# Expert rows loaded for all nodes at once, in both layers, and eight norm row buffers in place of four

### What is the reference?

```python
# layer 0: x + shared + routed, each node has its two best experts
routed = jnp.einsum('bsed,bse->bsd', priv, mask)
...
# graph mean block, on the normed x
x = x + _L1_gnn_ref(_layernorm(x, axis=-1), ...)
    agg = jax.ops.segment_sum(x[nbr], dst, num_segments=n)
    return x @ W1.T + b1 + mean @ W2.T + b2
...
# layer 1
sel = jnp.take_along_axis(expert_out, topk_idx[:, :, :, None], axis=2)
moe = jnp.sum(topk_w[..., None] * sel, axis=2)
y = x + moe
return (y - mu) / jnp.sqrt(var + EPS) * gamma + beta
```

### What does the change do?

`picked` holds 25 tiles in place of 6 (`PICKS`), and in layer 1 `y` holds 25 in place of 20. So the waits of SyncE for a free place (`pair_added`, `y_free`) go. In layer 0 all 25 loads are issued first, then the weights of the mean block, then the normed rows' writes; before, the weights came first, and the loads and the writes took turns. In layer 1 the `y` loads run eight tiles ahead of the `picked` loads, and the output is written behind all loads. Two tiles share one semaphore, which also counts the `y` loads in layer 1. `n_rows` has 8 buffers, four of them taken from `means`. On VectorE, the turning of the mean block's weights moves from the front of `mean_vector` to a point behind the statistics of the third group.

```diff
@@ -114,7 +114,7 @@
     NC = ceil_div(NI, CI)
     RING, LAG = 12, 6
     FB = 6
-    PICKS, OUTS, BEHIND, YS, NR = 6, 4, 7, 20, 4
+    OUTS, BEHIND, NR = 4, 7, 8
     GROUPS = [range(0, 6), range(6, 12), range(12, 17), range(17, 21), range(21, 24), range(24, NT)]
     NGR = len(GROUPS)
     HOOK = 2
@@ -1431,8 +1431,11 @@
         assert arena.used <= (arena.words if layer == 0 else w2_next_at)
         assert route_end <= (now_at if layer == 0 else arena.used)
         arena.used = base if layer == 0 else w2_next_at
-        m.picked = arena.take(PICKS, 2, D)
-        m.y = arena.take(YS, D)
+        m.picked = arena.take(NT, 2, D)
+        if layer == 1:
+            arena.used = 0
+            m.y = arena.take(NT, D)
+            assert arena.used <= base
         return m
 
 
@@ -1443,9 +1446,9 @@
     sums = arena.take(NT, D + 2)
     wT = arena.take(2, K, D)
     b12 = arena.take(2, D)
-    n_rows = arena.take(4, D)
+    n_rows = arena.take(NR, D)
     n_T = arena.take(2, K * P)
-    means = arena.take(4, D)
+    means = n_rows[:, 4:8, :]
     r_cnt = arena.take(NT)
     w2_next_at = arena.words - EX[1] * (FF[1] // P) * D
     W2_HALF = EX[1] // 2
@@ -1500,7 +1503,9 @@
     hid_ready = sem("expert_hidden_ready")
     second_psum = sem("expert_output_product")
     tout_ready = sem("expert_output_ready")
-    picked_landed, picked_landed_from = local_landed + x_landed, local_counts + [16, 16, 32]
+    picked_landed = local_landed + x_landed + table_landed + [stream_written]
+    picked_landed_from = local_counts + [16, 16, 32] + [table_value(1, max(range(i, NT, FB))) for i in range(FB)]
+    picked_landed_from.append(16 * (NIC + 2))
     pair_scaled = sem("expert_rows_scaled")
     pair_summed = sem("expert_rows_summed")
     pair_added = sem("expert_rows_added")
@@ -1515,8 +1520,9 @@
         return layer * ceil_div(NT - j % slots, slots) + j // slots + 1
 
     def wait_picked(engine, layer, j):
-        s = j % PICKS
-        engine.wait_ge(picked_landed[s], picked_landed_from[s] + 16 * slot_count(layer, j, PICKS))
+
+        s = j // 2
+        engine.wait_ge(picked_landed[s], picked_landed_from[s] + 16 * len(PAIRS[s]) * (1 if layer == 0 else 3))
 
     def wait_tile_out(engine, layer, q):
         s = q % OUTS
@@ -1610,10 +1616,8 @@
         if j == 0:
             for i in range(NTILES[layer] - OUTS, NTILES[layer]):
                 wait_tile_out(q, layer, i)
-        if j >= PICKS:
-            q.wait_ge(pair_added, layer * NT + j - PICKS + 1)
         rows = pair_rows[layer][1:SPARE_ROWS, :].rearrange("(k t p) d -> t p k d", k=2, p=P)
-        q.dma_start(m.picked[0:n, j % PICKS, :, :], rows[j, 0:n, :, :]).then_inc(picked_landed[j % PICKS], 16)
+        q.dma_start(m.picked[0:n, j, :, :], rows[j, 0:n, :, :]).then_inc(picked_landed[j // 2], 16)
 
 
     def experts_gpsimd(g, layer):
@@ -1663,7 +1667,7 @@
                 gamma_gpsimd(g, j)
 
     def pairs_gpsimd(g, layer, j):
-        rows = spaces[layer].picked[:, j % PICKS, :, :]
+        rows = spaces[layer].picked[:, j, :, :]
         g.wait_ge(pair_scaled, layer * NT + j + 1)
         g.tensor_tensor(rows[:, 0, :], rows[:, 0, :], rows[:, 1, :], ALU.add).then_inc(pair_summed, 1)
 
@@ -1738,7 +1742,7 @@
         for j in range(NT + 1):
             if j < NT:
                 wait_picked(a, layer, j)
-                rows = m.picked[:, j % PICKS, :, :]
+                rows = m.picked[:, j, :, :]
                 for k in range(2):
                     o = a.activation(rows[:, k, :], rows[:, k, :], ACT.Copy, scale=m.pair_w[:, k, j:j + 1])
                 o.then_inc(pair_scaled, 1)
@@ -2143,6 +2147,8 @@
     norm_row = sem("mean_row_normed")
     n_gathered, n_gathered_from = gathered[0:4], counts[0:4]
     norm_landed = [sem(f"norm_rows_landed{i}") for i in range(4)]
+    norm_landed += [firsts_landed, rows_landed, lanes_landed, local_rows_landed]
+    norm_landed_from = [0] * 4 + [16, 16 * 4, 16 * CI, 16]
     own_row = sem("own_row_normed")
     mean_row = sem("mean_row_ready")
     turned_psum = sem("mean_rows_turned")
@@ -2153,24 +2159,25 @@
     n_sums_done = sem("neighbour_sums_added")
     x_graph_value = {j: 2 * NT + j + 1 for j in range(NT)}
 
+    def wait_norm_written(engine, j):
+        engine.wait_ge(norm_landed[j % NR], norm_landed_from[j % NR] + 16 * (j // NR + 1))
+
     def n_value(g):
         return n_gathered_from[g % 4] + 16 * sum(group(i) for i in range(g % 4, g + 1, 4))
 
     def mean_sync(q):
         q.wait_ge(second_psum, qi(0, NTILES[0] - 1))
         sorted_back_sync(q)
+        for j in range(NT):
+            pairs_sync(q, 0, j)
         for n, name in ((0, "L1_gnn_W1"), (1, "L1_gnn_W2")):
             q.dma_start(wa[:, n, :, :], dr[name].rearrange("(o p) i -> p o i", p=P)).then_inc(mean_w_landed, 16)
         for n, name in ((0, "L1_gnn_b1"), (1, "L1_gnn_b2")):
             q.dma_start(b12[:, n, :], dr[name].partition_broadcast(P)).then_inc(mean_w_landed, 16)
-        for i in range(NT + 2 * PICKS):
-            if i < NT:
-                pairs_sync(q, 0, i)
-            if i >= 2 * PICKS:
-                j = i - 2 * PICKS
-                n = rows_of(j)
-                q.wait_ge(norm_row, j + 1)
-                q.dma_start(norm_table[j * P:j * P + n, :], n_rows[0:n, j % NR, :]).then_inc(norm_landed[j % 4], 16)
+        for j in range(NT):
+            n = rows_of(j)
+            q.wait_ge(norm_row, j + 1)
+            q.dma_start(norm_table[j * P:j * P + n, :], n_rows[0:n, j % NR, :]).then_inc(norm_landed[j % NR], 16)
         for n, name in ((0, "L1_ffn_gamma"), (1, "L1_ffn_beta")):
             q.dma_start(gamma_beta[:, n, :], dr[name].partition_broadcast(P)).then_inc(shared_landed, 16)
         for e in range(EX[1]):
@@ -2180,8 +2187,8 @@
         w2_next_sync(q, range(W2_HALF, EX[1]))
 
     def mean_gpsimd(g_):
-        for j in range(NT - 4, NT):
-            g_.wait_ge(norm_landed[j % 4], 16 * slot_count(0, j, 4))
+        for j in range(NT - NR, NT):
+            wait_norm_written(g_, j)
         g_.wait_ge(sd_ready, 1)
         g_.wait_ge(ring_ones, 2)
         for g in range(NG):
@@ -2261,10 +2268,8 @@
         m, nodes = spaces[layer], GROUPS[n]
         for j in list(nodes) + [None]:
             if j is not None:
-                if layer == 1:
-                    v.wait_ge(y_landed[j % 4], y_value(j))
                 v.wait_ge(pair_summed, layer * NT + j + 1)
-                v.tensor_tensor(row(j), row(j), m.picked[:, j % PICKS, 0, :], ALU.add).then_inc(pair_added, 1)
+                v.tensor_tensor(row(j), row(j), m.picked[:, j, 0, :], ALU.add).then_inc(pair_added, 1)
             i = nodes[-1] if j is None else j - 1
             if i >= nodes[0]:
                 v.wait_ge(pair_added, layer * NT + i + 1)
@@ -2282,13 +2287,15 @@
         vo(v.reciprocal(rstd[:, part], rstd[:, part]))
         vo.wait()
 
-    def mean_vector(v):
+    def mean_weights_vector(v):
         v.wait_ge(mean_w_landed, 64)
         v.tensor_tensor(b12[:, 0, :], b12[:, 0, :], b12[:, 1, :], ALU.add).then_inc(b12_ready, 1)
         for n in range(2):
             v.wait_ge(wT_psum, 4 * (n + 1))
             v.tensor_copy(wT[:, n, :, :].rearrange("p i o -> p (i o)"),
                           bank[4 + n][:, 0:K * D]).then_inc(wT_ready, 1)
+
+    def mean_vector(v):
         v.wait_ge(sorted_row_landed, 64)
         vo(v.tensor_scalar(s_loc, sorted_value, -1.0, None, ALU.add))
         vo.wait()
@@ -2305,11 +2312,13 @@
         for n in range(NGR + 1):
             if n < NGR:
                 group_stats(v, 0, n, lambda j: x[:, j, :])
+            if n == 2:
+                mean_weights_vector(v)
             if n:
                 group_root(v, 0, n - 1)
                 for j in GROUPS[n - 1]:
                     if j >= NR:
-                        v.wait_ge(norm_landed[j % 4], 16 * slot_count(0, j - NR, 4))
+                        wait_norm_written(v, j - NR)
                     ln_row(v, n_rows[:, j % NR, :], j).then_inc(norm_row, 1)
         v.wait_ge(ring_ones, 2)
         sums_flat = sums.rearrange("p a b -> p (a b)")
@@ -2324,7 +2333,7 @@
                 j = g // 2
                 if g % 2 == 0:
                     if j < 4:
-                        v.wait_ge(norm_landed[j % 4], 16 * slot_count(0, max(o for o in range(NT) if o % 4 == j), 4))
+                        wait_norm_written(v, max(range(j, NT, NR)))
                     else:
                         v.wait_ge(turned_psum, 2 * (j - 3))
                     ln_row(v, n_rows[:, j % 4, :], j).then_inc(own_row, 1)
@@ -2364,11 +2373,6 @@
 
 
     beta_added = sem("beta_added")
-    y_landed, y_landed_from = norm_landed, [16 * ceil_div(NT - i, 4) for i in range(4)]
-
-    def y_value(j):
-        return y_landed_from[j % 4] + 16 * (j // 4 + 1)
-
     y_free = sem("last_rows_added")
     scaled_in = sem("last_rows_scaled")
     scaled = sem("last_rows_times_gamma")
@@ -2380,47 +2384,43 @@
```

(30 more changed lines are left out.)

### Where does the old version spend its time?

How to read it: one execution, slowest core, us unless ns; L and a number is a source line. 1 busy time by engine, 2 the same in 40 slices (tenths; PEclk the granted TensorE clock), 3 DMA queues, 4 the chain that set the end, 5 groups by cost and what they waited for, 6 DMA issues and landing times.

```text
span 3022.1 us, 39670 instructions
## 1 busy us (share of the span) xinstructions
PE 2173.5 (72%) x10562; PEld 1723.5 (57%) x10562; DVE 1742.8 (58%) x4161; ACT 1107.1 (37%) x2947; POOL 2004.9 (66%) x1998
## 2 busy tenths in 40 slices
PE   5377767774777777788999888916666655749990
PEld 3255555553555555577889788804444443649980
DVE  6768988784677777873322222254554444563337
ACT  1486556652656665533233222330000000213333
POOL 2777767723777777777777777637777777027655
PEclk9677877787777777888999999957887767759995
DMA  5454455533555555314311111158333333312225
GB/s 129 123 134 129 126 119 135 134 93 99 134 131 135 135 132 132 93 50 133 112 31 33 33 33 32 38 154 264 102 104 102 103 102 99 102 54 72 73 64 168
DMA packets 211595, 315.02 MB, mean 104 GB/s; under 512 B 65825, under 2 KB 157044, under 8 KB 211092
## 3 DMA queue, kind: packets, MB, share of 16 engines
q0 software_dynamic: 84048, 198.89, 24.7%
q1 hardware_dynamic: 126342, 113.20, 12.9%
q10 hardware_dynamic: 990, 0.41, 0.1%
HBM read 276.44 MB, written 36.29 MB: 103 GB/s over the span
## 4 chain that ended last, share of the span: by engine, by line
PE 25%; POOL 17%; issue 6%; DVE 5%; DMA 5%; ACT 1%; SPq 0%; DVEq 0%; POOLq 0%
POOL arena L2192 8%; PE bank L1796 6%; PE bank L1913 6%; POOL sorted_places L1337 6%; PE bank L2250 3%; PE bank L1864 3%; PE bank L1877 3%; DMA arena<-norm_table,arena 3%; POOL arena L1636 1%; POOL pair_rows L1643 1%; PE bank L1824 1%; PE bank L2217 1%; DMA arena<-pair_rows 1%; PE bank L1899 1%; PE bank L1816 1%
## 5 line engine op out<-in xcount | busy, mean ns | idle before, releaser
L682 POOL DMA_INDIRECT arena<-table,arena x830 | 808.8, 974 | 351.8 <-issue 236.4
L820 PE MATMUL bank<-arena 128*128 128x264 f32 x1660 | 609.9, 515 | 180.8 <-DVE arena L1059 111.5
L820 PEld LDWEIGHTS bank<-arena 128*128 128x128 f32 x1660 | 381.8, 249 | 292.0 <-issue 85.7
L1337 POOL DMA_INDIRECT sorted_places<-edge_value,edge_place x391 | 426.8, 1092 | 119.2 <-issue 119.2
L2192 POOL DMA_INDIRECT arena<-norm_table,arena x415 | 405.9, 978 | 138.1 <-issue 116.1
L2250 PE MATMUL bank<-arena 128*128 128x258 f32 x830 | 303.0, 528 | 149.2 <-DMA arena<-norm_table,arena 145.6
L1719 ACT ACTIVATE arena<-bank,arena 128x128 f32<-128x128 f32 x704 | 200.8, 369 | 420.1 <-PE bank L1796 420.1
L2250 PEld LDWEIGHTS bank<-arena 128*128 128x128 f32 x830 | 206.4, 260 | 234.8 <-DMA arena<-norm_table,arena 190.1
L1796 PE MATMUL bank<-arena 128*128 128x128 f32 x2816 | 336.6, 276 | 0.2 <-DVE arena L2120 0.2
L2345 DVE TENSOR_TENSOR arena<-arena,bank 128x258 f32 x415 | 175.9, 424 | 274.1 <-PE bank L2250 248.9
L1059 DVE TENSOR_TENSOR arena<-arena,bank 128x264 f32 x830 | 312.9, 422 | 27.0 <-PE bank L820 23.0
(11 more groups left out here) (320 smaller groups left out, 3121.0 us busy)
## 6 DMA issues: line engine op xcount, KB each, us to landing
arena<-local_rows SPq DMA_DIRECT2D x206, 128.0 KB, 3.2
arena<-in_L_ffn_w SPq DMA_DIRECT2D x32, 512.0 KB, 10.1
arena<-table,arena POOLq DMA_INDIRECT x830, 2.9
arena<-pair_rows SPq DMA_DIRECT2D x48, 256.0 KB, 4.2
arena<-in_L_ffn_W1p SPq DMA_DIRECT2D x8, 1024.0 KB, 12.2
arena<-in_L_ffn_W2p SPq DMA_DIRECT2D x8, 1024.0 KB, 12.4
arena<-norm_table,arena POOLq DMA_INDIRECT x415, 2.8
table<-arena SPq DMA_DIRECT2D x48, 132.0 KB, 2.3
```

Source lines behind the costliest of these rows:

```text
L682: g_.indirect_dma_start(out=ring[:, c % (RING * G), :], out_offset=None, in_=tables[layer], in_offset=bass.IndirectOffsetOnAxis(ap=item_sr ...
L820: p.matmul(bank[SUM_BANKS[i % 4]][:, 0:ROW], sum_hot[:, (g % 3) * G + k, :], ring[:, i % (RING * G), :], start=True, stop=True).then_inc(s ...
L1337: g.indirect_dma_start(out=sorted_places, out_offset=bass.IndirectOffsetOnAxis(ap=edge_at[0:n, c:c + 1], axis=0), in_=edge_value[0:n, c:c ...
```

### How long did it take before?

| | us |
|---|---|
| median of 3 executions | 3011.72 (3011.45 to 3018.01) |
| profiled execution, its own time | 3023.38 |
| span of its profile | 3022.1 |
| last expert matmul of layer 0 ends; combining starts | 1970.3 |
| first gather of the graph mean block | 2039.05 |
| last output row of layer 1 ready on VectorE; combining starts | 2943.9 |
| last row added by VectorE | 3017.5 |

### What was predicted before the run?

It took waits for load places and norm row writes, holding back VectorE in two combining stages, as the removable limit: 3011.7 - 10 (layer 0) - 5 (layer 1) = 2997 us, range 2989 to 3005.

### Did it help?

Change in run time: -0.28%.

The kernel with the change takes 3004.6 us, the median of 14 executions (2997.95 to 3015.43); the kernel before, timed beside it, 3013.89 us (3009.34 to 3022.79). The ratio is 0.9972, 95% interval 0.9960 to 0.9985: 8.4 us faster, between 4.5 and 12. The profiled execution of the changed kernel took 2997.95 us, with a span of 2996.6. That span is 25.5 us shorter than the one of before, but 11.4 us of the difference lie ahead of the last expert matmul of layer 0 (1970.25 against 1958.89), where the program is the same. So stages are compared, not spans.

A forecast was written before the change was run, and what follows sets the result against it.

The forecast's parts named there:

- Layer 0's stage: Last expert matmul of layer 0 to first gather: 16 us saved minus 6 given back, about 10 us net.
- three waits that go: Layer 0's stage: two load waits and one wait on a written norm row, 4.70 + 4.19 + 4.16 = 13.1 us, all removed.
- earlier start of VectorE: Layer 0's stage: first add at 1985.4 though data was there at 1980.4; key decoding before the data saves about 3 us.
- The mean block's weights were to cost 6 us in mid-stage: Layer 0's stage: weights queue behind 6.5 MB of expert rows; 3 us turning plus 2 to 3 us wait fall in mid-stage.
- The assumed 300 GB/s: Layer 0's load burst: rate from 262 KB in 0.87 us, by which the mean block's weights land near 2000 us.
- Layer 1's stage: From 2944 us to the end: removing two waits for places saves 5 us net; VectorE's other work stays.
- 1.5 and 3.5 us of VectorE's waits for load places: Layer 1's stage: two waits for places, 5.38 and 4.26 us, hold VectorE back by only about 1.5 and 3.5 us.
- Slower by late weights and a long stand in mid-stage: Layer 0's stage: late mean weights and norm writes stall VectorE 15 us or more, layer 1's rows slow; about 3015 us; slower 0.05.

### Why was the prediction right or wrong?

The main cause of the measured outcome: in layer 0's combining stage VectorE no longer waits for expert rows that had no place to land in, nor for written norm rows that had no second buffer. With the layer 0 part of the change alone that stage took 58.2 us in place of 68.8 and the kernel was 0.38% faster (0.23 to 0.54%). With the layer 1 part alone the kernel measured 0.07% faster, with an interval that includes no change. The whole change measured 0.28% faster (0.15 to 0.40%), 3004.6 us, where 2997 was forecast, with 15 us of gain.

- **Layer 0's stage, 10 us forecast, 10.35 measured: right in size, by luck.** The forecast was 13.1 us for three waits that go, 3 us for an earlier start of VectorE, less 6 us for the mean block's weights. Measured were 9.1, 3.0 and 1.7: two errors of some 4 us cancelled.
- **The three waits were over-sized.** They were priced by the lengths of two loads and a write in the chain of waits, 4.70 + 4.19 + 4.16 us. Behind the second group's statistics, where they stood, the stage became 7.4 us shorter with 1.7 us of weight work moved there, so what was removed is worth 9.1. VectorE stood still there for 11.2 us less (16.8 before, 5.5 after), and its own instructions, the weight work left out, took 2.2 us more. By kind of wait, over the whole stage: for written norm rows 11.8 us before and 4.4 after, for summed expert rows 6.1 and 1.8. With four norm row buffers in place of eight the stage took 61.5 us, so the second set of buffers is worth 3.1. With the mean block's weights loaded and turned first again it took 59.3, so that move is worth 0.8 at most. By subtraction (10.35 - 3.1 - 0.8), if the parts add up, some 6 us are left for the places of the expert rows and the order of loads and writes, which were not run alone.
- **The mean block's weights were to cost 6 us in mid-stage: too high.** They cost 1.7 us of VectorE's time (0.42 and 1.28) and no wait. The work was over-sized at 3 us; before the change it had been busy for 1.8 (0.43, 0.69 and 0.69). TensorE, which waits for the weights, started on them 31.0 us behind the last expert matmul. The forecast had VectorE there at about 30 us with 2 to 3 us to wait; it came at 33.8 and had none. The assumed 300 GB/s held over the burst as a whole: the 24th load of 256 KB, issued at 1976.79, landed 7.2 us later, 21.4 us behind the first issue, which makes 294 GB/s. In mid-burst the rate was higher. 10 us of it, in windows of the kernel after (us, PE, PEld, DVE, ACT and POOL busy, PEclk, DMA share, GB/s):

```profile
1972.60:1982.60 10.00, 0.00 (x0) 0.00 (x0) 8.10 (x26) 6.79 (x16) 6.45 (x8) 0.50 1.09 345
```

  The Trainium skill, DMA: Bandwidth & Descriptors, section Specifications, gives about 358 GB/s as the limit of one core on HBM; this trace agrees, at 345 here and 350 in layer 1.
- **The earlier start was sized about right, and more was there to have.** Before, VectorE's first add stood 15.1 us behind the last matmul, and its data was there at 10; it moved to 11.2, of which 3.0 us were left at the end of the second group's statistics. Now its data was there at 9.0. The key decoding, now at the front of the stage, ran into GpSimd's memset: one VectorE instruction on 128x415 numbers took 5.42 us beside a memset of 5.49, and 0.37 in the run with the weights first. The Trainium skill, SBUF — State Buffer, section "SBUF: two separate sides", says that the two engines share one port pair, which an instruction of GpSimd keeps to its end while one of VectorE that wants the pair stands blocked. The trace agrees: the instruction ended 0.3 us behind the memset, and it did so in all five kernels that decode the keys there.
- **Layer 1's stage, 5 us forecast: wrong, and the step that failed.** It measured 0.9 us, 0.7 of it at VectorE's last add, and even that is not told from nothing: with layer 1's part alone and layer 0's part alone the last add came at 73.25 and 73.31 us behind the last expert row. What failed is the step from waits to time: the forecast took off 5 us of waits and put a later start and slower adds at nothing. From its first add to its last VectorE did stand still for 4.8 us less, but it began 3.0 us later and was busy for 1.2 us more (54.5 to 55.7). The forecast took 1.5 and 3.5 us of VectorE's waits for load places. The first was no such wait: VectorE stood still for 1.61 us in the second group before and for 1.55 after, with all rows loaded freely, across a ScalarE table load of 1.28 us, which has ScalarE weight the next rows later. The second, waits of 1.59 and 1.84 us in the fourth group, did go, but 1.06 us came back at once: GpSimd now summed four tiles and not two while VectorE added six rows to `x`, in 5.26 us in place of 4.20; 2.6 us were won in that group. And the forecast missed a new cost. The change issues nine loads of `y` ahead of the first expert rows and counts two tiles on one semaphore, so the first add moved from 7.4 to 10.4 us behind the last expert row, and the lag at the end of the third group's statistics was 1.9 us. With `y` loaded in turn with the expert rows the first add came at 9.8 us and the last add 1.2 us sooner; with a semaphore for each of the first tiles as well, at 7.4 us, but the last add moved by only 0.15 us more. Behind the fourth group the two kernels take 23.98 and 23.99 us: there VectorE's own work, nearly without a gap, sets the pace.
- **Slower by late weights and a long stand in mid-stage** had 5% and did not come about.

What stays open: the stages add up to 11.2 us, the medians differ by 9.3 and the ratio says 8.4, with 4.5 to 12 as its interval. The difference is within that uncertainty, and no experiment assigns it.

### What carries over to other kernels?

Deeper buffers pay by the engine's idle time that they end, less what the same engine then shares with others. A transfer in the chain of waits is not yet that idle time: in layer 1 5.38 us of a load stood in the chain and 1.6 us of idle time on VectorE, which stayed, across a table load, when the wait for the place was gone; in layer 0 13.1 us in the chain were worth 9.1. When a ring of buffers becomes "load all at once", look at the first item: what is issued ahead of it, and whether its semaphore also counts the second one. Here that cost 3 us at the start, 1.9 of it still there when the third group closed, against the 2.6 us that the removed waits gave. Behind loads sent in one burst a write can take longer (5.87 us against 1.74 at the same place before), and extra buffers on the writing side were worth 3.1 us with the burst; what they are worth without it was not run.

### What did the runs show of the hardware that was not expected?

- A VectorE instruction on 128x415 f32 numbers in SBUF took 5.42 us beside a GpSimd memset of 5.49 us, 0.37 us clear of it. Before the change it took 0.54. Five kernels that start it inside the memset show 5.4 to 5.6 us, three that start it behind the memset 0.4 to 0.8.
- Six VectorE adds of 128x256 f32 took 4.20 us with two GpSimd adds of the same size beside them, 4.73 with three and 5.26 with four.
- The 256 KB loads landed a median of 4.2 us behind their issue before the change and 6.3 us after it, while the middle of the bursts ran at 345 to 350 GB/s.
- The stretch ahead of the change, with the same program, ended between 1955.5 and 1970.3 us in the eight profiles, while the first stage repeated within 0.7 us among the kernels that had layer 0's full change (58.2 to 58.9).
